# A batch as the unit of self attention, and two heads turned early in cross attention

**Profiler page.** The page is one execution under the profiler, slowest core; times in us unless marked ns, Lnnn a source line. Parts: engine busy times, 40 slices in busy tenths (PEclk is TensorE's granted clock), DMA queues, the critical chain, the costliest instruction groups (busy, mean ns, idle before and its releaser), DMA issues. The chain is left out here.

```text
span 2198.6 us, 34729 instructions
## 1 busy us (share of the span) xinstructions
PE 1801.9 (82%) x12166; PEld 1307.0 (59%) x12166; DVE 1254.8 (57%) x2531; ACT 796.7 (36%) x1875; POOL 267.4 (12%) x307
## 2 busy tenths in 40 slices
PE   0499999997588592999599999998797797399977
PEld 0255555555466361666488888887565475266654
DVE  3456666665556425567566666766687222465662
ACT  1154444443234130555233333332554121144430
POOL 0000000000000101200023222321210101132210
PEclk7699999999689595999799999999799698599985
DMA  4200000000500112000111111110431501100000
GB/s 147 86 8 8 8 7 7 7 0 5 177 1 0 39 46 64 15 22 8 39 40 38 55 40 38 38 56 9 134 101 38 192 29 34 56 15 15 15 10 17
DMA packets 71455, 91.58 MB, mean 42 GB/s; under 512 B 9579, under 2 KB 61930, under 8 KB 71278
## 3 DMA queue, kind: packets, MB, share of 16 engines
q1 hardware_dynamic: 69710, 82.73, 12.2%
q0 software_dynamic: 1536, 3.67, 0.5%
q10 hardware_dynamic: 96, 3.67, 0.5%
HBM read 83.63 MB, written 10.09 MB: 43 GB/s over the span
## 5 line engine op out<-in xcount | busy, mean ns | idle before, releaser
L1337 DVE TENSOR_REDUCE a_nmax<-ps 112x2 f32<-112x750 f32 x192 | 171.2, 933 | 109.7 <-PE ps L1168 68.3
L1188 PEld LDWEIGHTS ps<-ident,a_probs 112*125 112x125 f32 x1152 | 155.4, 190 | 86.4 <-DVE a_probsT L1329 43.4
L1188 PE MATMUL ps<-ident,a_probs 112*125 112x112 f32 x1152 | 193.3, 290 | 13.1 <-DVE a_probsT L1329 13.1
L1259 ACT ACTIVATE a_probs<-ps,a_nmax 112x375 f32<-112x375 f32 x384 | 188.5, 574 | 11.5 <-DVE a_nmax L1337 10.8
L1676 PE MATMUL ps<-e_x_high,e_w_high 128*114 128x448 f32 (+1 forms) x432 | 161.0, 373 | 23.7 <-DVE e_down_low L1801 14.1
L1677 PE MATMUL ps<-e_x_low,e_w_high 128*114 128x448 f32 (+1 forms) x432 | 159.4, 369 | 0.0
L1678 PE MATMUL ps<-e_x_high,e_w_low 128*114 128x448 f32 (+1 forms) x432 | 159.4, 369 | 0.0
L1329 DVE COPY a_probsT<-ps 125x336 f32<-125x336 f32 x288 | 136.1, 500 | 28.5 <-PE ps L1188 26.5
L222 PE MATMUL ps<-ident,xn 112*128 112x112 f32 x144 | 29.2, 398 | 148.9 <-DVE xn L182 136.9
L1735 ACT ACTIVATE e_sig<-ps 114x448 f32<-114x448 f32 (+1 forms) x108 | 58.6, 542 | 217.2 <-PE ps L1678 217.2
L1775 DVE TENSOR_TENSOR e_gated<-ps,e_sig 114x448 f32<-114x448 f32 (+1 forms) x108 | 66.9, 620 | 107.6 <-ACT e_sig L1735 107.6
(11 more groups left out here) (358 smaller groups left out, 3850.8 us busy)
## 6 DMA issues: line engine op xcount, KB each, us to landing
e_w<-in_L_ffn_W SPq DMA_DIRECT2D x16, 1024.0 KB, 10.1
e_w_loaded<-in_L_ffn_W SPq DMA_DIRECT2D x36, 341.0 KB
e_w<-in_L_ffn_w SPq DMA_DIRECT2D x16, 512.0 KB, 8.9
a_cT<-in_ctxT SPq DMA_DIRECT2D x16, 375.0 KB, 3.0
e_down_loaded<-in_L_ffn_W SPq DMA_DIRECT2D x18, 228.0 KB
sorted_x<-in_zeros ACTq DMA_DIRECT2D x2, 1792.0 KB, 12.5
e_x_tile<-sorted_x SPq DMA_DIRECT2D x14, 256.0 KB, 2.8
sorted_y<-e_o_tile SPq DMA_DIRECT2D x28, 128.0 KB, 1.7
```

What stands on the lines that cost most here:

```text
L1188: last = nc.tensor.transpose(ps[0:KT, TURN[at % 2], t * TQ:(t + 1) * TQ], probs[:, at % 8, t * KT:(t + 1) * KT], ident[0:TQ, 0:TQ])
L1259: nc.scalar.activation(probs[:, (4 * i + j) % 8, :], ps[0:TQ, j, 0:CK], ACT.Exp, bias=nmax[:, i % 8, j:j + 1]).then_inc(exped, 1)
L1337: nc.vector.tensor_reduce(nmax[:, i % 8, 2 * pair:2 * pair + 2], ps[0:TQ, 2 * pair:2 * pair + 2, 0:CK], AX.X, ALU.max, negate=True).then_i ...
```

**Timings so far.**

- median of 3 runs: 2198.5 us (2189.36 to 2204.36)
- profiled execution: 2200.43 us, span 2198.6 us
- TensorE matmul busy: 1801.9 us (82%), x12166
- TensorE weight loads busy: 1307.0 us (59%), x12166
- VectorE busy: 1254.8 us (57%), x2531
- ScalarE busy: 796.7 us (36%), x1875
- GpSimd busy: 267.4 us (12%), x307
- mean granted TensorE clock: 0.889

**Computes.**

```python
# inside the first feed-forward block (heads of 16 columns, 112 keys)
def _mha(x, wi, bi, wo, bo):
    qkv = x @ wi.T + bi
    q, k, v = (heads(t) for t in jnp.split(qkv, 3, axis=-1))
    scores = jnp.einsum('bhqd,bhkd->bhqk', q, k) / jnp.sqrt(hd)
    attn = jax.nn.softmax(scores, axis=-1)
    o = jnp.einsum('bhqk,bhkd->bhqd', attn, v)
    return o.transpose(0, 2, 1, 3).reshape(B, S, D) @ wo.T + bo
...
# layers 1 to 3: 375 keys; layer 1 with projections ("linear"), layer 2 on the
# context as it is ("raw"), layer 3 with projections, rotation and a mask ("rope")
scores = jnp.einsum('bhqd,bhkd->bhqk', Q, K) * scale
attn = jax.nn.softmax(scores, axis=-1)
context = jnp.einsum('bhqk,bhkd->bhqd', attn, V)
return context @ Wo + bo
```

**Change tried.** Self attention gets a function of its own, `self16`. It projects q and k of all batches at once, 448 columns a matmul; a step is a batch: 16 score matmuls on row tiles, four maxima of four heads each, 16 exponentials without sums, four turns of four heads each, four copies (two on ScalarE, two on VectorE), 16 value matmuls with a column of ones that gives the sums. In `cross16` the second head's turn moves ahead of the first pieces, ScalarE copies two turned heads and VectorE two, and the pieces have other places: the output projection O comes one group later, the first projections and the bias B in another order; in "rope" GpSimd takes the first half of the keys ahead of the queries.

```diff
 # cross16
-    first = {"linear": ["B", "q", "k0", "k1"], "rope": ["B", "q", "k0", "s0", "k1", "s1"], "raw": []}[kind]
-    places = {"linear": {0: (["v01"], [], ["q"]), 1: (["v2"], [], ["k0"]), 2: (["R"], [], ["k1"]), 3: (["H"], ["O"], [])},
-              "rope": {0: (["v01"], [], ["q"]), 1: (["v2"], [], ["k0"]), 2: (["R"], ["s0"], ["k1"]), 3: (["H"], ["O", "s1"], [])},
-              "raw": {0: ([], [], []), 1: ([], [], []), 2: (["R"], [], []), 3: (["H"], ["O"], [])}}[kind]
+    first = {"linear": ["q", "k0", "k1", "B"], "rope": ["q", "k0", "s0", "k1", "s1", "B"], "raw": []}[kind]
+    places = {"linear": {0: (["v01"], ["O"], []), 1: (["v2"], [], ["k0"]), 2: (["R"], [], ["q"]), 3: (["H"], [], ["k1"])},
+              "rope": {0: (["v01"], ["O"], []), 1: (["v2"], [], ["k0"]), 2: (["R"], ["s0"], ["q"]), 3: (["H"], ["s1"], ["k1"])},
+              "raw": {0: ([], ["O"], []), 1: ([], [], []), 2: (["R"], [], []), 3: (["H"], [], [])}}[kind]
...
 # TensorE, turn
-                    if j == 2:
-                        pe.wait_ge(copied_act, i + 1)
-                    else:
-                        pe.wait_ge(copied_dve, 3 * i + (1 if j == 3 else j - 1))
+                    pe.wait_ge(copied_act if j >= 2 else copied_dve, 2 * i + j - 1)
...
                 if before_:
                     turn(i - 1, 0)
+                    turn(i - 1, 1)
                 for name, n in pieces(i, 0):
                     piece(name, n)
-                if before_:
-                    turn(i - 1, 1)
                 if 2 <= i <= GROUPS_ALL + 1:
                     values(i - 2)
...
 # ScalarE, ahead of the four exponentials of a step
             def copy_turned(i):
-                act.wait_ge(turned, 4 * i + 1)
                 if i >= 2:
                     act.wait_ge(heads_ready, i - 1)
-                nc.scalar.activation(probsT[:, 4 * i % 8, :], ps[0:KT, TURN[0], 0:3 * TQ], ACT.Copy).then_inc(copied_act, 1)
+                for j in range(2):
+                    act.wait_ge(turned, 4 * i + j + 1)
+                    nc.scalar.activation(probsT[:, (4 * i + j) % 8, :], ps[0:KT, TURN[j], 0:3 * TQ], ACT.Copy).then_inc(copied_act, 1)
...
 # VectorE
-                if 1 <= i <= GROUPS_ALL:
-                    copy_turned(i - 1, 1)
...
+def self16(nc, core, tag, A, xn, xnT, before, out, prefetch):
+    places = {0: ([], ["v0", "v1"], []), 1: ([], ["v2"], []), 2: ([], ["v3"], [])}
+    def pieces(n, at):
+        extra = [(name, 0) for name in places[n][at]] if n in places else []
+        return extra + ([("RHO"[at], n - 2)] if 2 <= n < B + 2 else [])
+    STEPS = B + 2
...
+            # TensorE
+            def project(w, half, chunk, to):
+                for k in range(KD):
+                    last = nc.tensor.matmul(ps[:, to, 0:HALF], w[:, k, half * P:(half + 1) * P], xnT[:, k, chunk * HALF:(chunk + 1) * HALF],
+                                            start=k == 0, stop=k == KD - 1)
+                last.then_inc(made, 1)
...
+            def scores(n):
+                if n:
+                    pe.wait_ge(exped, 16 * n)
...
+                for g in range(G):
+                    half, odd = g // 2, g % 2
+                    for j in range(4):
+                        rows = slice(32 * j, 32 * j + 32)
+                        last = nc.tensor.matmul(ps[0:TQ, j, g * TQ:(g + 1) * TQ], qm[rows, odd, half, n * TQ:(n + 1) * TQ],
+                                                kT[rows, half, n * TQ:(n + 1) * TQ], start=True, stop=True)
...
+            for n in range(STEPS):
+                turning = 1 <= n <= B
+                if n < B:
+                    scores(n)
+                if turning:
+                    turn(n - 1, 0)
+                    turn(n - 1, 1)
+                for name, m in pieces(n, 0):
+                    piece(name, m)
+                if turning:
+                    turn(n - 1, 2)
+                    turn(n - 1, 3)
+                for name, m in pieces(n, 1):
+                    piece(name, m)
+                if turning:
+                    values(n - 1)
+                for name, m in pieces(n, 2):
+                    piece(name, m)
...
+            # ScalarE
+            for n in range(STEPS):
+                turning = 1 <= n <= B
+                if turning:
+                    copy_turned(n - 1, 0)
+                if n < B:
+                    for j in range(4):
+                        act.wait_ge(max_ready, 4 * n + j + 1)
+                        if j == 2 and turning:
+                            copy_turned(n - 1, 2)
+                        for g in range(G):
+                            nc.scalar.activation(probs[:, n % 2, j, g * TQ:(g + 1) * TQ], ps[0:TQ, j, g * TQ:(g + 1) * TQ], ACT.Exp,
+                                                 bias=nmax[:, n % 2, j, g:g + 1]).then_inc(exped, 1)
...
+            # VectorE
+            for n in range(STEPS):
+                turning = 1 <= n <= B
+                if n < B:
+                    for j in range(4):
+                        dve.wait_ge(scored, 4 * n + j + 1)
+                        nc.vector.tensor_reduce(nmax[:, n % 2, j, :], ps[0:TQ, j, 0:G * TQ].rearrange("p (g k) -> p g k", g=G), AX.X, ALU.max,
+                                                negate=True).then_inc(max_ready, 1)
+                        if j == 1 and turning:
+                            copy_turned(n - 1, 1)
...
 # network
-            attention(nc, core, "s0", "self", {**const, **sub("L0_ffn_", dict(
...
+            self16(nc, core, "s0", {**sub("L0_ffn_", dict(
```

More of the change, by code:

```diff
@@ L979, in pieces @@
         for name in places[i % G][at]:
-            m = n - 1 if name in "RHO" else n if name[0] == "v" else n + 1
+            m = n - 2 if name == "O" else n - 1 if name in "RH" else n if name[0] == "v" else n + 1
             if 0 <= m < B:
@@ L983, in pieces @@
         return out
-    STEPS = GROUPS_ALL + G
+    STEPS = GROUPS_ALL + G + 1
     order = [(name, 0) for name in first] + [p for i in range(STEPS) for at in range(3) for p in pieces(i, at)]
@@ L1088, in _ @@
                 else:
[L1089 to L1095, removed]
+                    for k in ((None, 0, 1) if n == 0 else (0, None, 1)):
+                        if k is None:
+                            pool.wait_ge(piece_read, number["q", n])
+                            for odd in range(2):
+                                g_.tensor_tensor(q_cos[:, odd, :, :], q_sb[:, 0, :, :], bcast(cosq[:, odd, :], 1, KD), ALU.mult).then_inc(q_turned, 1)
+                                g_.tensor_tensor(q_sin[:, odd, :, :], q_sb[:, 1, :, :], bcast(sinq[:, odd, :], 1, KD), ALU.mult).then_inc(q_turned, 1)
+                            pool.wait_ge(q_turned, 4 * n + 4)
+                            g_.tensor_tensor(qm[p][:], q_cos[:], q_sin[:], ALU.add).then_inc(qm_ready, 1)
+                            continue
                         pool.wait_ge(piece_read, number[f"k{k}", n])
@@ L1194, in values @@
                 p = n % 2
-                pe.wait_ge(copied_act, i + 1)
-                pe.wait_ge(copied_dve, 3 * i + 3)
+                pe.wait_ge(copied_act, 2 * i + 2)
+                pe.wait_ge(copied_dve, 2 * i + 2)
                 if g == 0:
@@ L1326, in copy_turned @@
                 dve.wait_ge(turned, at + 1)
-                if j == 1 and i >= 2:
+                if j == 2 and i >= 2:
                     dve.wait_ge(heads_ready, i - 1)
@@ L1349, in _, with piece, turn, values @@
                     piece(name, n)
+def self16(nc, core, tag, A, xn, xnT, before, out, prefetch):
+    ps, ident = core["ps"], core["ident"]
+    HD, G = 16, 4
+    TURN, OUT, PIECE = (4, 5), 6, 7
+    places = {0: ([], ["v0", "v1"], []), 1: ([], ["v2"], []), 2: ([], ["v3"], [])}
[3 more added lines that the diff above has]
+    STEPS = B + 2
+    order = [("B", 0)] + [p for n in range(STEPS) for at in range(3) for p in pieces(n, at)]
+    number = {p: k + 1 for k, p in enumerate(order)}
+    with ExitStack() as c:
+        sb = lambda name, shape, t=FP32: c.enter_context(nc.sbuf_tensor(f"{tag}_{name}", shape, t))
+        sem = lambda name: core["phases"].sem(f"{tag}_{name}")
+        wo, bo, mask = sb("wo", [P, KD, D]), sb("bo", [TQ, D]), sb("mask", [P, 2])
+        wq, wk, wv = sb("wq", [P, KD, D]), sb("wk", [P, KD, D]), sb("wv", [P, KD, D])
+        bq, bk, bv = sb("bq", [P, KD]), sb("bk", [P, KD]), sb("bv", [P, KD])
+        loads = [(w[:], A[name].rearrange("(k p) n -> p k n", p=P)) for w, name in ((wq, "wq"), (wk, "wk"), (wv, "wv"))]
+        loads += [(bq[:], A["bq"]), (bk[:], A["bk"]), (bv[:], A["bv"]), (mask[:], A["mask"]), (wo[:], A["wo"]),
+                  (bo[:], A["bo"].partition_broadcast(TQ))]
+        core["phases"].ask(tag, loads)
+        before()
+        qm, kT = sb("qm", [P, 2, KD, N]), sb("kT", [P, KD, N])
+        v, bv_wide, bo_all = sb("v", [TQ, B, H, HD + 1]), sb("bv_wide", [P, KD, TQ]), sb("bo_all", [TQ, D])
```

(184 more changed lines are left out.)

2 lines of the change are left out of this document (1 added, 1 removed).

**Outcome.** Run time went down by 3.9%.

| | |
|---|---|
| median after (4 runs) | 2109.88 us (2105.06 to 2115.32) |
| median before, with the run beside it (4 runs) | 2193.93 us (2187.12 to 2204.36) |
| span of the profiled execution after | 2107.4 us |
| TensorE matmul, VectorE, ScalarE busy after | 1736.1, 1175.9, 806.9 us |
| mean granted TensorE clock after | 0.899 |

The ratio of the times is 0.9614, with a 95% interval of 0.9565 to 0.9663: faster by 84 us, where 55 were forecast, and outside the range of 2120 to 2168.

The account below looks back on a forecast made before the run. The prediction held old self attention bound by waits between heads, not by any engine's limit. Its terms: 2198.5 - 49 (self) - 4 (with projections) - 5 (rotary) + 3 (without projections) = 2143 us; range 2120 to 2168, 8 chances in 10.

Parts of the forecast that it names:

- 143 us instead of 94: Self attention stage: old form 143 us, new form 94 us, so 49 us saved, all on the path.
- The loop of 7.6 us: New self attention, one batch from scores to next scores: 7.6 us, 8.2 with slack, 66 us for eight batches.
- The forecast's own path: New self attention loop: scores 1.1, turn 0.7, two copies 0.55 each, exponentials 4.3, handovers 0.4 us.
- The exponentials' overlap: New self attention on ScalarE: overlapped exponentials take 0.27 us each instead of 351 ns, so 16 take 4.3 us.
- The projections ahead: In front of the new self loop: eight projections of 448 columns, 1.7 us each, 14 us, 18 with low clock at first.
- The drain: End of the new self attention stage: the drain of two steps, put at 10 us.
- heads go through one by one with a wait between each: Old self attention: heads pass singly in small instructions with waits between, 17.9 us a batch, no engine at its limit.
- The stage with projections: Cross attention: the second early turn lets TensorE run on; at most 10 us can be won, 4 taken.
- The rotary one: Cross attention, rotary stage: 5 us won.
- The one without projections: Cross attention: ScalarE copies twice ahead of its exponentials, 3.86 us become 4.4 against 4.4 a group; 3 us lost.

**Why the time came out below the range.**

The change took 84 us off 2194; 55 were forecast, with a range that ended at 2120 us where the kernel took 2110.

**The main cause.** Self attention carries it: between the square roots of the layernorms around it lay 167.4 us before and 89.4 after, 78 of the 91 us that the two traces differ by; with the new self attention and the old cross attention the kernel took 2119 us. In the old form, at full clock, a batch took 16.75 us on TensorE, and 8.4 of them were not heads but pieces in its fixed order: the projections, the wait for 16 masked copies of the query on VectorE, the output projection with its wait. With the projections of seven of the eight batches left out of the old kernel, it took 2160.4 us instead of 2197.3, and this stretch fell by 41.2 us to 126.2. The new form makes the query and key projections of all batches ahead, in 13.1 us (563.8 to 576.9), with two masked copies instead of 16, and does most of the other pieces beside the work of ScalarE and VectorE on the heads; a batch takes 7.0 us.

So the projections account for 41 of the 78 us, less the 13 that the query and key projections cost ahead. The other 50 lie in the rest of the stage, above all in the loop: without projections a batch of the old form still took 12.4 us.

**What the single parts carry.** With score matmuls over all 128 rows instead of four row tiles (32 rows each) side by side, a batch took 8.9 us instead of 7.0, and the stretch grew from 89.4 to 107.1 us. With one copy for each head instead of one for four, a batch took 7.4 us at full clock, some 3 us over the stage; the stretch grew to 95.5, in part by a lower clock. Small transposes that kept TensorE busy in its waits in the old form took 4.8 us off. These were tried from both ends, so they do not add up to 78. What carries the rest of the loop's gain is argued and not shown: the rows of heads and the output projection, which with its wait stood for 3.1 us in each old batch, the smaller output projection (4 instead of 8 passes), the sums by a column of ones and the maxima of four heads at once were not tried alone.

**Where the forecast failed.** It saw a loop of scores, turn (transpose), copy and exponentials in which ScalarE's work comes last, and it sized the old stage and the new one. ScalarE's part of the loop was as described, but it did not end last, and three sizes were off.

- "143 us instead of 94" took the old stage from a window of the trace that cut off both ends. The stage ran from 566.3 to 722.5 us, which is 156: 13 us were missed. A window for a sum must reach from the last instruction of the stage before to the first of the stage behind.
- The loop of 7.6 us, rounded up to 8.2 for slack, measured 7.01 in the steady batches, and eight batches took 56.7 us (576.9 to 633.5) instead of 66. The forecast's own path, from the scores to the end of the last exponential, took only 6.50 us: 1.62 to the first copy instead of 1.8, 0.86 for the two copies instead of 1.1, 4.02 for the exponentials, as the next instruction overlaps them, instead of 4.3, and nothing of the 0.4 for handovers. But the next scores came 0.5 us after the last exponential (612.81 against 612.30). They stood behind the output projection, this behind the values, and the values waited for VectorE's second copy, the end of 3.9 us of VectorE's work almost without a gap (606.88 to 610.77). The forecast left this chain out of its loop; that 7.6 lay so near to 7.0 is in part luck, as the two errors have opposite signs.
- The exponentials' overlap was estimated well. The Trainium skill ("ScalarE: Activation LUTs", What ACT_TABLE_LOAD costs) says that activations back to back overlap by about 93 ns. The traces come near: in the old stage an exponential of 351 ns overlapped the next instruction by about 110 ns, and in the new loop exponentials start 236 ns apart, the first of eight recorded as 348 ns long and the later ones as longer.
- The projections ahead, 18 us "with a low clock at first", took 13.1: the passes of 448 columns started every 0.38 us from 564.2 us on, and the granted clock was 1.00 from 564. In the old form it was at half for the first 24 us of the stage, in which TensorE was busy for only 15. Here, too, is some luck: with the old cross attention put back, the clock rose only between 566 and 568 us, and the first scores came 1.6 us later.
- The drain, the work behind the last batch's exponentials, was put at 10 us and measured 9.8.

These make up 13 + 14.4 us, and 1.4 more came as the stage started sooner: 78 instead of 49.

**The reading of the old stage was half wrong.** The forecast said that heads go through one by one with a wait between each. At full clock score and turn of a head follow every 0.30 us where nothing stands between, and most of TensorE's waits stood at the pieces: 16.3 us of them in the old stage were for the masked queries, and 3.3 for copies of turned heads.

**The context stages** are a small part. The stage with projections won 8.2 us, twice the 4 that were forecast: TensorE was busy for 177.2 of 199.2 us before and for 175.9 of 191.0 after, so its idle time fell from 22.0 to 15.1 us; which of the moved pieces did it was not tried. The rotary one won 4.9 (5 forecast), but in three kernels with the new cross attention it took 251.8 to 260.1 us, so this size is not firm. The one without projections stayed at 162.4 us (3 lost were forecast). The forecast divided a window of 140 us by 32 to get 4.4 us a group; the groups took 3.92 us without a piece and 4.32 and 4.76 with pieces, 4.23 in the mean. Now that ScalarE copies two turned heads ahead of its exponentials, a group takes 4.20 or 4.30 us, with a piece or without: what the plain groups lost, the others won. With the old cross attention put back, the three stages took 199.2, 264.0 and 162.3 us again.

**What to carry to other kernels.**

Where TensorE follows a fixed order, look first at what stands between the repeated steps and waits for another engine; taking it out in front, or making the steps long enough to hide it, can be worth more than faster steps (here 41 us with the projections left out, at most 18 for scores on row tiles). The engine with the longest chain in a loop need not be the one that ends it: follow every engine to the instruction that starts the next round. Row tiles pay where several run side by side and few changes to full-row matmuls remain: with one head at a time they made the old kernel 2.2% slower. For a forecast, cut a stage at instructions that mark its ends, not at round numbers of the window.

**What the runs showed of the hardware.**

- Matmuls on a 32-row tile that alternate with matmuls on 112 rows hardly overlap: with the old self attention's scores put on row tiles, one head at a time, score and turn of a head took 0.62 us instead of 0.30 at full clock. The Trainium skill ("TensorEngine Tiling (Array Packing)", Key Properties) says that a change of the tiling mode drains TensorE; the rows agree.
- The granted clock does not simply follow the busy time of the profile. In that form of the kernel (row tiles, one head at a time) it was 0.61 over 30 us in which TensorE was busy for 29.93, much of them with 32-row matmuls, while in the new form it was 1.00 over 48 us with 39.07 busy. Matmul ends are modelled, so part of such busy time may be waiting. The Trainium skill ("TensorE: Matmul & The Clock Gate", What's actually happening) says that the gate follows how busy the array has been; a busy share read from the profile would not have told it here.
- In the old kernel the clock was at its lower level (1.2 GHz) for the first 24 us of the stage with TensorE busy for 15.1 of them; the added transposes raised that to 17.3 and left the clock at 0.50.
